# Eight-core gated cross-attention layer: the four loads of the value weights move from SyncE's queue to ScalarE's

### What is the reference?

```python
x = x + tanh(g_xattn) * xattn(layernorm(x), ctx, ctx, mask)
x = x + tanh(g_ffn) * ffn(layernorm(x), w_gate, w_up, w_down)

def xattn(q, k, v, mask):
    qp, kp, vp = relu(q @ Wq + bq), relu(k @ Wk + bk), relu(v @ Wv + bv)
    logits = relu(qp @ kp.T) / sqrt(512) + mask      # no softmax
    return relu(logits @ vp)

def ffn(x, w_gate, w_up, w_down):                    # integer weights / 127
    return (silu(x @ wg.T) * (x @ wu.T)) @ wd.T
```

### What does the change do?

The four loads of `w_v` leave SyncE's program, where they stood between the loads of `first_in`. ScalarE issues them as its first four instructions, ahead of its casts. Sizes, destinations and semaphores are the same, and no wait is changed.

```diff
@@ SyncE
                     sp.dma_start(rows[:, 1, P:D], first_in[cols, D + P:2 * D]).then_inc(ctx_loaded, 16)
                 else:
                     sp.dma_start(pair(c), first_in[cols, :]).then_inc(wk_ctx_loaded[c], 16)
-                sp.dma_start(raw[:, c, :], w_v[cols, :]).then_inc(wv_loaded[c], 16)
@@ ScalarE
             copy = ACT.Copy
+            for c in range(DC):
+                act.dma_start(raw[:, c, :], w_v[c * P:(c + 1) * P, :]).then_inc(wv_loaded[c], 16)
             for c in range(DC):
                 act.wait_ge(wk_ctx_loaded[c], 16)
```

### What did one profiled run look like?

How to read it: one execution, slowest core, us unless ns; L and a number is a source line. 1 busy time by engine, 2 the same in 40 slices (tenths; PEclk the granted TensorE clock), 3 DMA queues, 4 the chain that set the end, 5 groups by cost and what they waited for, 6 DMA issues and landing times.

```text
span 243.6 us, 3036 instructions; the slowest of 8 cores (242.4 to 243.6 us)
## 1 busy us (share of the span) xinstructions
PE 238.2 (98%) x1079; PEld 197.3 (81%) x1079; DVE 176.6 (73%) x281; ACT 116.2 (48%) x202; POOL 59.0 (24%) x74
## 2 busy tenths in 40 slices
PE   7899999999999999999999999999999999999995
PEld 5688888888888888888788888888888888888894
DVE  4355997867977789887495979698898699942111
ACT  2356448745332543262744996766766584000000
POOL 0200613005000000069930001865969000000000
PEclk9999999999999999999999999999999999999999
DMA  4998999997994000000000000000001990004111
GB/s 128 302 305 215 319 317 322 343 310 212 252 311 134 3 3 3 0 0 1 8 0 3 0 0 0 3 3 1 0 0 18 240 261 0 4 30 148 66 63 43
DMA packets 10249, 26.60 MB, mean 109 GB/s; under 512 B 856, under 2 KB 1248, under 8 KB 10224
## 3 DMA queue, kind: packets, MB, share of 16 engines
q1 hardware_dynamic: 7296, 16.26, 21.4%
q0 software_dynamic: 2928, 10.03, 14.9%
HBM read 24.19 MB, written 2.10 MB: 108 GB/s over the span
## 4 chain that ended last, share of the span: by engine, by line
PE 95%; DMA 3%; SPq 0%; ACT 0%; DVE 0%; issue 0%
PE banks L1340 8%; PE banks L1341 8%; PE acc L1341 7%; PE acc L1340 7%; PE acc L1155 6%; PE acc L1153 6%; PE banks L1153 6%; PE acc L1154 6%; PE banks L1155 6%; PE banks L1154 6%; PE banks L1416 4%; PE banks L1415 4%; PE acc L1416 3%; PE acc L1415 3%; DMA raw<-w_v_dram 3%; PE acc L1268 2%
## 5 line engine op out<-in xcount | busy, mean ns | idle before, releaser
L474 POOL TENSOR_TENSOR query_w<-gate_up 128x256 fp32r<-128x256 f32 x6 | 5.9, 996 | 76.4 <-PE banks L1155 46.5
L1416 PE MATMUL banks<-gate_up,value_hidden 128*128 128x512 f32 x48 | 18.7, 389 | 0.0
L1000 DVE SCALAR_TENSOR_TENSOR rows<-acc,small,rows 128x512 f32<-128x512 f32 (+1 forms) x4 | 2.7, 685 | 15.6 <-PE acc L1416 13.5
L760 DVE TENSOR_REDUCE small<-gate_up 128x1 f32<-128x1536 f32 x8 | 13.6, 1740 | 0.0
L1153 PE MATMUL acc<-shared,key_query 128*128 128x512 f32 x32 | 12.7, 398 | 0.0
L1153 PE MATMUL acc<-value_hidden,key_query 128*128 128x512 f32 x32 | 12.6, 395 | 0.0
L1340 PE MATMUL acc<-turned,gate_up 128*128 128x512 f32 x32 | 12.6, 392 | 0.0
L1415 PE MATMUL banks<-gate_up,turned 128*128 128x512 f32 x32 | 12.5, 392 | 0.0
L1155 PE MATMUL acc<-shared,key_query 128*128 128x512 f32 x32 | 12.5, 391 | 0.0
L1155 PE MATMUL acc<-value_hidden,key_query 128*128 128x512 f32 x32 | 12.5, 390 | 0.0
L1341 PE MATMUL acc<-turned,gate_up 128*128 128x512 f32 x32 | 12.5, 390 | 0.0
(11 more groups left out here) (224 smaller groups left out, 722.6 us busy)
## 6 DMA issues: line engine op xcount, KB each, us to landing
mask_rows<-mask_t_dram SPq DMA_DIRECT2D x4, 1024.0 KB, 14.4
gate_up<-wu_t_dram POOLq DMA_DIRECT2D x4, 768.0 KB, 13.6
gate_up<-wg_t_dram POOLq DMA_DIRECT2D x4, 768.0 KB, 9.8
gate_up<-wd_t_dram POOLq DMA_DIRECT2D x4, 768.0 KB, 10.5
raw<-x_t_dram SPq DMA_DIRECT2D x2, 1024.0 KB, 12.8
rows<-x_dram SPq DMA_DIRECT2D x8, 256.0 KB, 14.3
out_dram<-rows SPq DMA_DIRECT2D x7, 256.0 KB, 2.3
rows<-first_in_dram SPq DMA_DIRECT2D x3, 512.0 KB, 10.0
```

The source lines that it names most:

```text
L474: pool.tensor_tensor(s1[w], a21[w], a22[w], ALU.add).then_inc(sums_ready, 1)
L760: nc.vector.tensor_reduce(weight_max[:, i:i + 1], gate_up_piece(gate_up_order[i])[1].bitcast(f32), AX.X, ALU.max, apply_absolute_value=Tru ...
L1416: last = mm(tile[:, :], hid_lo(b, c)[:, cols], down_again[c], start=False, stop=(c == HC - 1))
```

### What were the times without the change?

| | before |
|---|---|
| time, median of 3 runs | 245.62 us (245.13 to 246.77) |
| profiled execution, its own time | 245.38 us |
| its span on the slowest core | 243.6 us (cores: 242.4 to 243.6) |
| TensorE matmul busy | 238.2 us (98%) |
| VectorE busy | 176.6 us (73%) |
| ScalarE busy | 116.2 us (48%) |
| chain that ended last | TensorE 95%, DMA 3% |
| DMA traffic of one core | 26.60 MB, mean 109 GB/s |

### Did it help?

Change in run time: +1.8%.

The changed kernel takes 250.22 us (median of 9 runs) where the kernel before takes 245.39 us (10 runs): a ratio of 1.0183, with a 95% interval of 1.0163 to 1.0203. That is 4.8 us slower by the two medians and 1.8% by the ratio; the forecast was 245.4 us. The profiled execution of the changed kernel took 250.09 us, with a span of 248.3 us against 243.6 us.

What follows compares the result with a forecast made beforehand. After the first microseconds TensorE was taken to set the end almost alone. A gain of 0.69 us and a loss of 0.5 us summed to -0.2 us, giving 245.4 us, range 244.5 to 246.8 us.

Steps and rivals of the forecast that it cites:

- TensorE sets the end: Whole kernel after the first microseconds: TensorE almost alone sets the end, so the change is worth what it moves TensorE's first products.
- the wait of 0.69 us for the first value weights: TensorE's idle time before the value matmuls at 9.06 us; earlier issue of the value weights was to remove it, gaining 0.69 us.
- the delay of the first load of keys and context: At the start, value weights compete with this load, whose cast began at 3.80 us; put at 0.5 us lost.
- the hole from 3.8 to 6.4 us: DMA engines only half busy there, at 107 GB/s; a second queue may fill it; counted as nothing in the sum.
- ScalarE's issues: Four issues before ScalarE's first cast, claimed to fall in time in which it waited anyway; no size in the sum.
- The strongest way to the other side: Hole not filled, second load of keys and context at 12 us or later, TensorE waits some 2 us before second step: 247.5 us.

### Why was the prediction wrong?

The changed kernel is 4.8 us slower, at 250.22 us. Its main cause: the loads of value weights, issued at 0.74 us, move beside the first load of keys and context, which everything waits for, and the first piece of that load is cast only at 7.3 to 7.7 us on one core of each pair of neighbours instead of at 3.8 to 4.5 us. With the first load of value weights put back in its place and the other three issued by ScalarE only once the first piece of that load had landed, the cast began at 3.6 to 4.3 us on every core and the kernel took 246.37 us; with the same three loads issued at the start it took 249.71 us, the cast again at 6.75 to 7.13 us on one core of each pair. Some 2 us of the loss come from TensorE's clock, which fell to half after TensorE had sat mostly idle: with 12 more matmuls on constants to bridge the wait the changed kernel took 248.08 us, and 2.5 us (by the ratio) to 3.1 us (by the medians) of late data remained. That bytes beside the first load delay it is shown; why the delay is so much larger on one core of each pair stays open.

Point by point:

- The forecast said that TensorE sets the end, so that the change is worth what it moves the first products. That held: on the slowest core the second of the four steps of keys and values began 5.1 us later and the span grew by 4.7 us.
- It said that the wait of 0.69 us for the first value weights would go. It did, since they were cast 0.33 us after the first keys; but nothing came of it, since the keys themselves were late. The term was also too large: in the profile before only the slowest core (243.6 us) waited for these weights, and another core without that wait took 243.4 us, so removing it could have shortened that execution by only some 0.2 us.
- It put the delay of the first load of keys and context at 0.5 us, with no row behind the figure. This is the step that failed. The first cast of the slowest core began at 7.50 us in place of 3.80 us, 3.7 us later. The trace of the kernel before offered a bound that was not used: two queues that share evenly make a load of 0.33 MB wait for about twice its bytes, and its slowest core moved only 107 GB/s from 3.8 to 6.4 us, just after that load had landed; 0.33 MB more at 107 GB/s are 3.1 us, an estimate from these two numbers. Before the change one core of each pair already began slower (92 to 154 GB/s from 1.6 to 2.8 us), but it caught up at 306 to 357 GB/s by 4.0 us. What it did not show is that with the value weights moving beside the first load that core does not catch up: it had 106 to 154 GB/s from 1.6 to 4.0 us while its neighbour had 233 to 273.
- It had no term for the clock. In the kernel before the first product began at 5.18 us, with no gap behind the eight matmuls on constants; on the slowest core of the changed kernel it began at 8.08 us, after 2.69 us of idle time, its matmuls then started 0.43 us and not 0.23 us apart until 14 us, and some 2 us were lost on top of the wait.
- It said that a second queue may fill the hole from 3.8 to 6.4 us, in which the DMA engines moved only 107 GB/s. On the slow cores of the changed kernel it did not (101 to 133 GB/s from 4 to 6 us); their neighbours had 178 to 229. The 107 GB/s was also read from one core: in the kernel before the eight cores had 93 to 229 GB/s from 4 to 6 us.
- It said that ScalarE's issues fall into time in which it waited anyway. That held: its table load ended at 3.93 us, and it then waited 3.57 us for data.
- The strongest way to the other side, at 247.5 us, had the right sign and the wrong place. TensorE was to wait some 2 us for the second load of keys and context; that load was cast at 11.67 us, and TensorE, still in the key products of its first step until 14.2 us, never waited for it.

### What carries over to other kernels?

In this kernel the order of the issues on one queue worked as a priority list, and a second queue undid it: what was issued there moved beside the load that the first instruction needs, however much later its own data were wanted (three loads first wanted at about 14 us still made the kernel take 249.71 us). So issue the critical load first, and the rest behind it on the same queue or when it has landed. But what is wanted next must not come behind megabytes that another queue has already issued: with all four loads of value weights issued by ScalarE behind its first cast, after SyncE had issued 1.5 MB of later keys and context, the kernel took 255.26 us. If matmuls on constants bridge the time to the first data, a delay of the data can cost a second time, through the clock (some 2 us here), unless they are lengthened with it.

### What did the runs show of the hardware that was not expected?

- Neighbours are served unevenly in the first microseconds, and with the value weights beside the first load the slower one does not catch up: from 1.6 to 4.0 us 106 against 273 GB/s on cores 0 and 1 in the changed kernel, 219 against 249 in the kernel before. With one queue and the first value weights ahead of all it was 182 against 253. The slow core was the odd one in some pairs and the even one in others, and it changes: cores 0, 3, 5 and 7 in the changed kernel, 1, 3, 4 and 6 in the same kernel with 20 matmuls on constants.
- The share between the two queues was not always even. Begun together they took 69 and 61 packets in three microseconds (changed kernel, core 7). Where ScalarE's four loads were issued behind its first cast (core 5, from 3.5 us), with 1.5 MB already issued on SyncE's, it took 4 packets of 175 from 6 to 8 us. Why the second is so uneven stays open.
- The granted clock of a core's rows can read 1.00 in a stretch in which its matmuls start 0.43 us apart (core 7 of the changed kernel, 10.96 to 14 us). The spacing of equal matmuls is the surer sign.
